# Identity turns on TensorE between the steps of a masked attention

## The chip, the cores and the metric

The kernel runs on one core of a Trainium2 chip. The metric is the device time of one launch in microseconds (us). TensorE is called PE below, VectorE DVE, ScalarE ACT, GpSimd POOL and the queue that issues the loads and stores SP.

## What is computed

Two decoder layers on 64 sequences of 64 tokens with 128 channels: causal self-attention, cross-attention, a mixture of experts, a second self-attention, then a masked cross-attention and a quantised feed-forward layer. The change lies in the masked cross-attention of the second layer. Cut to that:

```python
x = x + _L1_xattn_ref(_layernorm(x, axis=-1), ctx_1024, ctx_1024, mask_BxS2_ik1)
x = x + _L1_ffn_ref(_layernorm(x, axis=-1), ...)      # whole-tensor max -> int8 steps -> gate, up, down

def _L1_xattn_ref(query, key, value, attention_mask):
    scores = jnp.einsum('bqd,bkd->bqk', query, key) / math.sqrt(emb)
    causal = jnp.triu(jnp.ones((Tq, Tk), dtype=bool), k=1)
    scores = jnp.where(causal[None, :, :], neg_inf, scores)
    scores = jnp.where((attention_mask == 0)[:, None, :], neg_inf, scores)
    attn = jax.nn.softmax(scores, axis=-1)
    return jnp.einsum('bqk,bkd->bqd', attn, value)
```

## The kernel before

The 4096 tokens lie as 32 units of 128 rows in the SBUF tensor X. The program is a chain of phases with a barrier between them (narrow attention, routing plan, experts, wide attention, tail). The change is in the last one, `tail_phase` (line 1883), which holds the masked attention, the quantised feed-forward layer and the output. Every engine has its own instruction list there, written out for NB = 8 blocks of four units; the lists meet through semaphores that count blocks.

One block of the masked attention takes these steps. DVE takes layer-norm statistics (`statistics(0, nb)`, line 2382), POOL the power -1/2 (`power`, 2063, one 128x4 operation on L2067), DVE the centre (`centres`, 2395), ACT writes the normalised rows xn (`normalise`, 2256). PE turns xn (`transpose_x`, 2131), ACT copies the result to xnT (`evacuate_xT`, 2266), PE adds mask and scores in one bank (`scores`, 2139: two bf16 matmuls for the causal and the padding mask and 16 small ones), DVE takes the row maxima (`maxima`, 2403), ACT the exponentials E with their sums (`exponentials`, 2272), DVE the reciprocals of the sums (`reciprocals`, 2413), POOL multiplies (`normalise_e`, 2069). PE turns E (`transpose_e`, 2156), ACT copies it (`evacuate_e`, 2283), PE weighs the values (`weigh_values`, 2164), and DVE adds to X (`add_residual`, 2420). For each finished block the second layer norm follows: `statistics(1, nb)`, `power(1, nb)`, `centres(1, nb)`, the rows XN on POOL (`normalise`, 2075; ACT and DVE take parts of the last ones) and their largest magnitude (`magnitude_x`, 2433). After the last block one scale over all XN is found, for which PE is used twice (`whole_max`), and the feed-forward layer begins (`turn_xq`, `gate_up`).

The lists are staggered by hand. In its block `blk` PE runs scores(blk+1), transpose_e(blk), transpose_x(blk+2), weigh_values(blk). ACT runs evacuate_e(blk), exponentials(blk+1), evacuate_xT(blk+2), normalise(0, blk+3). DVE runs maxima(blk+1), centres(1, blk-2), statistics(0, blk+3), add_residual(blk-1), reciprocals(blk+1), magnitude_x(blk-3), centres(0, blk+3), statistics(1, blk-1), and in blocks 0 to 2 the quantising of the feed-forward weights (L2535 to L2551). POOL runs normalise(blk-2), power(0, blk+3), normalise_e(blk+1), power(1, blk-1).

The feed-forward weights use PE and ACT inside these blocks. After block 3 PE turns them into the two banks `T_ps[0]` and `T_ps[1]` (`transpose_weights`, 2183). At the end of its block 4 ACT copies both banks out (`evacuate_weights`, 2289: L2291 and three times L2294) and counts `wt_ready` to 2. Until then `T_ps[1]` holds data; before and after that nobody reads it until `turn_xq(1)`. PE's list for the phase begins with transpose_x(0), the wait for the padding mask, scores(0) and transpose_x(1) (lines 2223 to 2226); the loop over the blocks follows.

An earlier phase has a helper `keep_warm` (line 73) that multiplies the identity with itself; the wide attention begins with 90 of those (L1623, recorded as L76).

Of the kernel before, what the change touches and what calls it, by code (L numbers as in the profile page):

```python
# [7 lines left out]
P = 128  # L8
# [1874 lines left out]
def tail_phase(nc, k):  # L1883
# [12 lines left out]
    with ExitStack() as ctx:  # L1896
# [3 lines left out]
        def ps(name, shape, dt=F32):  # L1900
            return ctx.enter_context(nc.psum_tensor(f"{n}_{name}_ps", shape, dt))

        def sem(name):
            return nc.alloc_semaphore(f"{n}_{name}")
# [53 lines left out]
        T_ps = [ps(f"T{i}", [P, 1024], BF16) for i in range(2)]  # L1958
# [33 lines left out]
        wt_ready = sem("wt_ready")  # L1992
# [137 lines left out]
        def _(pe):  # L2130
            def transpose_x(nb):
                pe.wait_ge(xn_ready, nb + 1)
                if nb >= 1:
                    pe.wait_ge(xnT_ready, nb)
                for u in range(UB):
                    mm = nc.tensor.transpose(xT_ps[:, u * P:(u + 1) * P], xn[:, nb % 2, u, :], k.ident[:])
                mm.then_inc(xnT_ps, 1)

            def scores(nb):
                p = nb % 2  # L2140
                bank = S_ps[p]
                if nb >= 2:
                    pe.wait_ge(e_ready, nb - 1)
                nc.tensor.matmul(bank[:, 0:UB * T], k.causal_queries[0:T, :], k.causal_keys[0:T, 0:UB * T],
                                 start=True, stop=False)
                nc.tensor.matmul(bank[:, 0:UB * T], k.of_batch[:], pad[:, nb * UB * T:(nb + 1) * UB * T],
                                 start=False, stop=False)
                pe.wait_ge(ctx_in[nb % AHEAD], (nb // AHEAD + 1) * 32)
                pe.wait_ge(xnT_ready, nb + 1)
                for b in range(BB):  # L2150
                    half = slice(64 * (b % 2), 64 * (b % 2) + 64)
                    mm = nc.tensor.matmul(bank[half, (b // 2) * T:(b // 2 + 1) * T], xnT[:, p, b * T:(b + 1) * T],  # L2152
                                          ctxT[:, nb % AHEAD, b * T:(b + 1) * T], start=False, stop=(b >= BB - 2))
                mm.then_inc(s_ps, 1)

            def transpose_e(blk):
                if blk >= 1:
                    pe.wait_ge(et_ready, blk)
                pe.wait_ge(en_ready, blk + 1)
                for u in range(UB):  # L2160
                    mm = nc.tensor.transpose(ET_ps[0:T, u * P:(u + 1) * P], E[:, blk % 2, u, :], k.ident[:])  # L2161
                mm.then_inc(et_ps, 1)

            def weigh_values(blk):
                if blk >= 2:
                    pe.wait_ge(x_done, blk - 1)
                pe.wait_ge(et_ready, blk + 1)
                for b in range(BB):
                    half = slice(64 * (b % 2), 64 * (b % 2) + 64)
                    mm = nc.tensor.matmul(PV_ps[blk % 2][half, (b // 2) * C:(b // 2 + 1) * C], ET[:, b * T:(b + 1) * T],  # L2170
                                          ctxK[:, blk % AHEAD, b, :], start=True, stop=True)
                mm.then_inc(pv_ps, 1)
# [10 lines left out]
            def transpose_weights():  # L2183
                pe.wait_ge(wq_steps, 9)
                for c in range(2 * NC):
                    mm = nc.tensor.transpose(T_ps[0][:, c * P:(c + 1) * P], w_q[:, c // NC, c % NC, :], k.identb[:])
                mm.then_inc(wt_ps, 1)
                for c in range(NC):
                    mm = nc.tensor.transpose(T_ps[1][0:ROWS[c], c * P:(c + 1) * P], wd_q[:, c * P:c * P + ROWS[c]], k.identb[:])
                mm.then_inc(wt_ps, 1)  # L2190
# [21 lines left out]
            def down(blk, half=None):  # L2212
# [7 lines left out]
                                              wdT[0:ROWS[c], c, :], start=(c == 0), stop=(c == NC - 1))  # L2220
                mm.then_inc(d_ps, 1)

            transpose_x(0)
            pe.wait_ge(pad_ready, 1)
            scores(0)
            transpose_x(1)
            for blk in range(NB):
                if blk + 1 < NB:
                    scores(blk + 1)
                transpose_e(blk)  # L2230
                if blk + 2 < NB:
                    transpose_x(blk + 2)
                weigh_values(blk)
                if blk == 3:
                    transpose_weights()
# [503 lines left out]
```

## Time and profile before

| | us |
|---|---|
| three runs | 1138.29, 1139.36, 1139.67 |
| median | 1139.36 |
| profiled execution | 1139.23 |
| its span | 1137.4 |
| tail phase within the span | from 1004.7 |
| masked attention, to PE's last work in it | about 1061.2 |
| second layer norm done, scale search begins | about 1068.2 |

The span is the part of the profiled execution between its first and last instruction; 1.8 us lie around it. All positions below are us from the span's start. The profile's column PEclk gives the TensorE clock that was granted, in parts of full speed: 1.00 is 2.4 GHz and 0.50 is 1.2 GHz. A busy PE in this profile includes the time in which a matmul's result is under way, so it says little on how full the array is. A stage's waits show which engine is late there.

### The profile page before, as it was taken

To read this page: it belongs to the slowest core of one execution; us is meant where nothing else is said; L and a number is where in the kernel's file an instruction comes from. 1 tells how busy PE (TensorE), PEld (TensorE's weight loads), DVE (VectorE), ACT (ScalarE), POOL (GpSimd) and SP (SyncE) were. 2 spreads that over 40 slices of the span, in tenths; PEclk is the share of its full clock that TensorE was granted. 3 is DMA by queue.
4 is the path that set the end of the run, shared out by engine and by line. 5 is a ranking of instruction groups with operands and counts; after the bars stand their busy time and mean duration, and the time that the engine had idled before them with its cause. 6 is when DMAs were issued, how large, how long until landed. Compare 5 with 4: busy or idle time off the path is not lost. (4 is left out here: it accounts for less than half of the span.)

```text
span 1137.4 us, 38813 instructions
## 1 busy us (share of the span) xinstructions
PE 995.9 (88%) x14857; PEld 803.7 (71%) x14860; DVE 841.8 (74%) x2012; ACT 582.9 (51%) x1012; POOL 582.1 (51%) x731
## 2 busy tenths in 40 slices
PE   5999999999954699999995999999999999958464
PEld 2666666666642599999994888888888888845213
DVE  4878787888739234444425999999999999748698
ACT  3665656677630365666632444444444444446465
POOL 4233324444300323333315888888888887626524
PEclk9999999999965699999997999999999999966565
DMA  8200000100000141111210000000000000042002
GB/s 244 118 2 0 2 12 11 29 21 28 11 29 0 29 122 49 46 48 46 50 29 13 21 14 10 12 12 9 12 12 12 9 12 3 1 106 64 1 0 75
DMA packets 36828, 37.52 MB, mean 33 GB/s; under 512 B 7126, under 2 KB 31001, under 8 KB 36362
## 3 DMA queue, kind: packets, MB, share of 16 engines
q1 hardware_dynamic: 31562, 27.26, 7.9%
q0 software_dynamic: 4320, 8.86, 3.1%
q8 instruction: 50, 0.82, 0.3%
q10 hardware_dynamic: 866, 0.33, 0.1%
q14 instruction: 30, 0.25, 0.1%
HBM read 27.59 MB, written 8.85 MB: 32 GB/s over the span
## 5 line engine op out<-in xcount | busy, mean ns | idle before, releaser
L1324 POOL DMA_INDIRECT e_x<-xn_rows,e_where x71 | 67.4, 950 | 168.1 <-DVE e_where L1305 120.0
L366 POOL TENSOR_SCALAR n_KX<-n_KT,n_of_head 128x512 f32<-128x512 f32 x124 | 84.2, 701 | 121.9 <-ACT n_KT L607 85.1
L1294 DVE COPY e_y<-e_Y_ps 128x128 f32<-128x128 f32 x71 | 20.7, 292 | 114.2 <-PE e_Y_ps L1260 105.9
L766 DVE TENSOR_REDUCE n_row_max<-n_S_ps 128x16 f32<-128x1024 f32 x64 | 78.1, 1221 | 27.1 <-PE n_S_ps L457 27.1
L1463 POOL TENSOR_TENSOR a_E<-a_E,a_rsum 128x512 f32<-128x512 f32 x64 | 66.7, 1043 | 50.9 <-DVE a_rsum L1824 50.9
L671 ACT ACTIVATE n_ET<-n_ET_ps 128x1024 f32<-128x1024 f32 x64 | 65.5, 1024 | 46.4 <-PE n_ET_ps L467 45.6
L467 PEld LDWEIGHTS n_ET_ps<-ident,n_E 128*128 128x128 f32 x512 | 57.0, 141 | 34.9 <-issue 20.1
L770 DVE TENSOR_TENSOR n_E<-n_S_ps,n_row_max 128x1024 f32<-128x1024 f32 x64 | 78.4, 1225 | 2.9
L1250 PE MATMUL e_G_ps<-e_xT,e_gate_here 128*128 128x128 f32 x568 | 77.3, 280 | 1.2 <-ACT e_up_here L1211 0.9
L1260 PE MATMUL e_Y_ps<-m_down_w,e_hT 128*128 x568 | 76.5, 278 | 1.4 <-issue 1.2
L1710 ACT ACTIVATE a_OT<-a_VQ_ps 128x512 f32<-128x512 f32 x64 | 38.2, 597 | 75.9 <-PE a_VQ_ps L1605 75.9
L1250 PE MATMUL e_U_ps<-e_xT,e_up_here 128*128 128x128 f32 x568 | 76.7, 279 | 0.0
L467 PE MATMUL n_ET_ps<-ident,n_E 128*128 128x128 f32 x512 | 68.3, 276 | 8.1 <-ACT n_E L663 8.1
L663 ACT ACTIVATE n_E<-n_E 128x1024 f32<-128x1024 f32 x64 | 67.3, 1052 | 14.2 <-DVE n_E L770 14.2
L1222 ACT ACTIVATE e_silu<-e_G_ps 128x512 f32<-128x512 f32 x71 | 42.4, 597 | 59.3 <-PE e_G_ps L1250 49.5
L480 PEld LDWEIGHTS n_PV_ps<-n_VB,n_ET 128*64 128x64 f32 x2048 | 64.9, 138 | 10.6 <-issue 10.6
L1250 PEld LDWEIGHTS e_G_ps<-e_xT,e_gate_here 128*128 128x128 f32 x568 | 71.2, 197 | 1.6 <-ACT e_up_here L1211 1.1
L1696 ACT ACTIVATE a_E<-a_E 128x512 f32<-128x512 f32 x64 | 40.2, 628 | 62.2 <-DVE a_E L1813 62.2
L1260 PEld LDWEIGHTS e_Y_ps<-m_down_w,e_hT 128*128 128x128 f32 x568 | 70.1, 194 | 2.1 <-issue 2.1
L480 PE MATMUL n_PV_ps<-n_VB,n_ET 128*64 128x18 f32 x2048 | 71.3, 212 | 0.0
L1250 PEld LDWEIGHTS e_U_ps<-e_xT,e_up_here 128*128 128x128 f32 x568 | 70.8, 196 | 0.0
L907 POOL DMA_INDIRECT a_expert_rows<-slot_out,a_where x64 | 63.6, 994 | 11.8 <-issue 8.2
(291 smaller groups left out, 2695.7 us busy)
## 6 DMA issues: line engine op xcount, KB each, us to landing
slot_out<-e_y SPq DMA_DIRECT2D x71, 64.0 KB
X<-in_x SPq DMA_DIRECT2D x8, 256.0 KB, 5.6
n_ctxT<-in_ctxT SPq DMA_DIRECT2D x8, 256.0 KB, 3.1
m_gate_w<-in_L_ffn_gate_w SPq DMA_DIRECT2D x1, 2048.0 KB, 8.1
m_up_w<-in_L_ffn_up_w SPq DMA_DIRECT2D x1, 2048.0 KB, 13.5
m_down_w<-in_L_ffn_down_w SPq DMA_DIRECT2D x1, 2048.0 KB, 17.9
xn_rows<-n_xn SPq DMA_DIRECT2D x8, 256.0 KB
t_ctxT<-in_ctxT SPq DMA_DIRECT2D x8, 256.0 KB
```

The costliest lines, as they stand in the source:

```text
L366: last = nc.gpsimd.tensor_scalar(KX[:, p, :, h * T:(h + 1) * T], src, of_head[:, h:h + 1], 1.0, ALU.mult, ALU.mult)
L467: mm = nc.tensor.transpose(ET_ps[:, j * P:(j + 1) * P], E[:, u % 2, j * P:(j + 1) * P], k.ident[:])
L480: mm = nc.tensor.matmul(PV_ps[64 * b:64 * b + 64, j * VW:(j + 1) * VW], ET[:, u % 2, j * P + b * T:j * P + (b + 1) * T], VB[:, p, (2 * u + ...
L663: nc.scalar.activation(E[:, u % 2, :], E[:, u % 2, :], ACT.Exp, scale=1.0 if is_cross(blk) else float(D0) ** -0.5).then_inc(e_ready, 1)
L671: nc.scalar.activation(ET[:, u % 2, :], ET_ps[:], ACT.Copy).then_inc(et_ready, 1)
L766: nc.vector.tensor_reduce(row_max[:, u % 2, :], src, AX.X, ALU.max).then_inc(max_done, 1)
L770: nc.vector.tensor_tensor(E[:, u % 2, :].rearrange("p (j t) -> p j t", t=T), src, row_max[:, u % 2, :].unsqueeze(2).broadcast_to([P, H, T] ...
L907: nc.gpsimd.indirect_dma_start(out=k.expert_rows[:, p, i, u, :], out_offset=None, in_=k.slot_out, in_offset=bass.IndirectOffsetOnAxis(ap=k ...
L1250: mm = nc.tensor.matmul(out[:, c * P:(c + 1) * P], w[:, p, c * P:(c + 1) * P], xT[:, p, :], start=True, stop=True)
L1260: mm = nc.tensor.matmul(Y_ps[p][:, 0:C], hT[:, p, c * P:(c + 1) * P], down_w[:, bass.ds(e * F + c * C, C)], start=(c == 0), stop=(c == FC ...
L1324: nc.gpsimd.indirect_dma_start(out=x[:, j, :], out_offset=None, in_=k.xn_rows, in_offset=bass.IndirectOffsetOnAxis(ap=where[:, j, :], axis ...
L1463: nc.gpsimd.tensor_tensor(e, e, rsum[:, g % 2, :].unsqueeze(2).broadcast_to([P, GH * UB, T]), ALU.mult)\
```

## The change

PE gets a helper that transposes the bf16 identity into columns 0 to 127 of `T_ps[1]`. It runs 80 of these ahead of transpose_x(0), 8 ahead of the wait for the padding mask, 16 after transpose_x(1), and in each block except 3 and 4 twelve ahead of transpose_e and twelve ahead of weigh_values: 248 in all. Their result is read by nobody. In block 5, after scores(6), PE now waits until ACT has copied the weights out of `T_ps[1]` (`wt_ready` at 2) before the turns start again. Nothing is removed, and the other engines' lists are as before.

```diff
+            def turn_identity(count):
+
+                for _ in range(count):
+                    nc.tensor.transpose(T_ps[1][:, 0:P], k.identb[:], k.identb[:])
+
+            turn_identity(80)
             transpose_x(0)
+            turn_identity(8)
             pe.wait_ge(pad_ready, 1)
             scores(0)
             transpose_x(1)
+            turn_identity(16)
             for blk in range(NB):
                 if blk + 1 < NB:
                     scores(blk + 1)
+                if blk == 5:
+                    pe.wait_ge(wt_ready, 2)
+                if blk not in (3, 4):
+                    turn_identity(12)
                 transpose_e(blk)
                 if blk + 2 < NB:
                     transpose_x(blk + 2)
+                if blk not in (3, 4):
+                    turn_identity(12)
                 weigh_values(blk)
```

## Rows read from the trace of the kernel before

**Rows 1.** Stages: us, busy time of PE, PEld, DVE, ACT, POOL, granted clock, DMA share, GB/s.

```profile
1004.70:1017.60 12.90, 5.71 (x45) 3.72 (x45) 8.66 (x42) 6.69 (x22) 4.28 (x8) 0.54 0.79 198
1017.60:1030.10 12.50, 12.50 (x92) 9.62 (x92) 9.18 (x42) 8.67 (x32) 4.78 (x5) 0.50 0.33 95
1030.10:1049.20 19.10, 15.08 (x137) 10.23 (x135) 16.38 (x82) 12.43 (x47) 13.03 (x22) 0.68 0.20 56
1049.20:1061.20 12.00, 9.69 (x75) 7.01 (x74) 7.45 (x33) 4.55 (x21) 8.03 (x15) 0.50 0.01 3
1061.20:1068.20 7.00, 0.00 (x0) 0.00 (x0) 5.97 (x25) 3.53 (x7) 2.50 (x4) 0.50 0.00 0
```

**Rows 2.** Waits of DVE from 1004 to 1070: us in total, times, longest.

```profile
DVE t_rsum L2418 <- ACT t_E L2279: 4.2, 3, 1.5
DVE t_row_max L2407 <- PE t_S_ps L2152: 1.4, 2, 0.9
```

**Rows 3.** Timeline, blocks 0 to 2: start, us, engine, line, operation, count, idle before.

```profile
1017.58 1.06 PE L2161 MATMUL t_ET_ps<-ident,t_E 128*64 128x128 f32 x4 [0.76 <-POOL t_E L2072]
...
1021.91 0.36 DVE L2541 TENSOR_SCALAR t_w_q<-t_w_t 128x384 bf16<-128x384 f32 x1
...
1023.15 0.42 DVE L2407 TENSOR_REDUCE t_row_max<-t_S_ps 128x4 f32<-128x256 f32 x1 [0.88 <-PE t_S_ps L2152]
...
1030.10 0.15 DVE L2400 SCALAR_TENSOR_TENSOR t_centre<-t_mv,t_rstd 128x4 f32<-128x4 f32 x1
```

**Rows 4.** Timeline, blocks 5 and 6, around the copy of the weights.

```profile
1048.69 0.58 ACT L2294 ACTIVATE t_wdT<-t_T_ps 128x128 bf16<-128x128 bf16 x3
...
1049.16 0.59 ACT L2287 ACTIVATE t_ET<-t_ET_ps 64x512 f32<-64x512 f32 x1
...
1050.95 0.18 DVE L2418 RECIPROCAL t_rsum<-t_row_sum 128x4 f32<-128x4 f32 x1 [1.26 <-ACT t_E L2279]
...
1056.38 0.18 DVE L2418 RECIPROCAL t_rsum<-t_row_sum 128x4 f32<-128x4 f32 x1 [1.38 <-ACT t_E L2279]
```

**Rows 5.** Timeline of PE: the same work at either clock, and bf16 turns.

```profile
592.04 4.59 PE L76 MATMUL a_Y_ps<-identb 128*128 128x128 bf16 x76 [1.37 <-PEq L92]
597.13 0.34 PE L76 MATMUL a_Y_ps<-identb 128*128 128x128 bf16 x3 [0.49 <-issue]
...
1030.33 1.97 PE L2170 MATMUL t_PV_ps<-t_ctxK,t_ET 64*64 64x128 f32 x16
...
1036.48 1.09 PE L2170 MATMUL t_PV_ps<-t_ctxK,t_ET 64*64 64x128 f32 x16
...
1038.73 0.69 PE L2152 MATMUL t_S_ps<-t_ctxT,t_xnT 128*64 128x64 f32 x16
1040.42 0.60 PE L2161 MATMUL t_ET_ps<-ident,t_E 128*64 128x128 f32 x4 [1.01 <-POOL t_E L2072]
...
1046.53 1.03 PE L2161 MATMUL t_ET_ps<-ident,t_E 128*64 128x128 f32 x4 [0.86 <-POOL t_E L2072]
...
1072.50 0.58 PE L2197 MATMUL t_T_ps<-identb,t_xq 128*128 128x128 bf16 x4 [2.62 <-ACT t_xq L2305]
```

**Rows 6.** The first turn of the phase, and the work ahead of the clock's rise.

```profile
1009.32 1.11 PE L2136 MATMUL t_xT_ps<-ident,t_xn 128*128 128x128 f32 x4 [6.65 <-ACT t_xn L2262]
...
1032.87 1.12 PE L2152 MATMUL t_S_ps<-t_ctxT,t_xnT 128*64 128x64 f32 x16
1033.93 1.06 PE L2161 MATMUL t_ET_ps<-ident,t_E 128*64 128x128 f32 x4
1035.43 1.12 PE L2136 MATMUL t_xT_ps<-ident,t_xn 128*128 128x128 f32 x4 [0.44 <-ACT t_xn L2262]
```

**Rows 7.** Half-microsecond stretches in which the granted clock moved, columns as in Rows 1.

```profile
1005.50:1006.00 0.50, 0.00 (x0) 0.00 (x0) 0.47 (x5) 0.00 (x0) 0.00 (x0) 0.74 0.19 41
...
1036.00:1036.50 0.50, 0.50 (x5) 0.17 (x3) 0.49 (x2) 0.00 (x0) 0.27 (x1) 0.54 0.00 0
...
1043.00:1043.50 0.50, 0.50 (x12) 0.50 (x10) 0.50 (x4) 0.50 (x6) 0.41 (x1) 0.79 0.00 0
```

## The prediction

> **What bounds the kernel now.** I read the table of stages first. The change touches the masked attention only, from 1004.7 to 1061.2; in most of it the granted clock is 0.50, the lower of the two levels, 1.2 GHz [rows 1]. PE is busy for all 12.50 us of the stretch from 1017.6 to 1030.1, and that is the one stretch where it has no idle time [rows 1]. Then I read the waits of DVE, the engine that holds the phase together. In the whole attention it waits 4.2 us for ACT's exponentials, in three places, and 1.4 us for PE's scores, in two [rows 2]. So a faster PE can take only the waits on PE, and those on ACT as far as ACT waits for PE. From the first centre of the second layer norm at 1030.10 [rows 3] to the copy of the weights, DVE and POOL answer each other (statistics, power, centre, rows XN, power): DVE is busy 16.38 and POOL 13.03 of 19.1 us, PE has 4 us free [rows 1], and the two places where DVE waits for PE are outside this stretch. The last 7 us before the scale search use no PE [rows 1].
>
> **Prices.** At the higher level the identity multiplied by itself took 4.59 us for 76, 0.060 us each; four bf16 turns at the lower level took 0.58 us, of which about 0.26 is the tail of the last, so 0.107 each [rows 5]. I take these for a turn of the identity, which no row shows. Twelve cost 0.72 us at the higher and 1.28 us at the lower level. The real steps, higher against lower: the turn of E 0.60 and 1.03, the 16 scores 0.69 [rows 5] and 1.12 [rows 6], the 16 weighings 1.09 and 1.97 [rows 5]. The turn of xn is like that of E; for the two mask matmuls ahead of the scores I take no saving, and 0.6 us.
>
> **The beginning: 80, 8 and 16 turns.** PE stands idle until 1009.32 for the first xn [rows 6]. 80 turns from 1004.7 at 0.060 us last 4.83 us, to 1009.55: they hold the first real turn up by 0.23 us, which that turn, 0.45 us shorter at the higher level, gives back. In the trace of before the clock fell at 1005.7, after PE had stood idle for 3 us [rows 6, 7]. If it still falls there, and rises some 3.5 us later (as it rose at 1036.5, 3.6 us after the scores of 1032.87 began a dense stretch [rows 6, 7]), about 33 turns cost 0.107 us instead of 0.060, and the first turn starts 1.8 us late; less the 0.45 that is 1.4 us. The next 24 turns fit into waits for the padding mask, for the loads and for E (PE waited 0.76 us for E at 1017.58 [rows 3]) at the higher level and add up to 1.2 us at the lower. Bounds for the beginning: -0.2 to +1.4; I take +0.2, as the row nearest to a turn, the 76 products, ran at the higher level right after a pause of 1.4 us.
>
> **Blocks 0 to 2.** DVE was free at 1022.27 (1021.91 + 0.36) and got block 2's scores at 1023.15, after 0.88 us [rows 3]. At the higher level the turn of E at 1017.58 is over 0.43 us sooner, so ACT's copy, its exponentials and DVE's quantising behind them are 0.4 us sooner, and DVE is free at 1021.9. PE's weighing begins when it did (12 turns, 0.72 us, take what the two shorter turns of E and xn free) and ends 0.9 us sooner, and the scores are 0.4 us shorter: they are there 1.3 us sooner, at 1021.8. So the maxima come at 1021.9: **1.25 us gained**. What follows up to 1030.10 is DVE and POOL work in order, so the centre there moves as much. A block now has 0.72 x 2 of turns and some 3.6 us of real work, 5.0 us, less than the 6.4 us that DVE and POOL need per block (three in the 19.1 us [rows 1]). If the clock stayed low, it would be 1.28 x 2 more on a PE that is already full: a loss of about 2.6 us a block.
>
> **Blocks 3 and 4** get no turns. In the trace of before the clock, once high, fell at 1043.3 in these very blocks with only real work to do [rows 7], so I expect it low again before block 5.
>
> **Block 5: the added wait.** This is where the change costs. Before, PE turned E of block 5 at 1046.53 [rows 5], while ACT copied the weights until 1049.27 (1048.69 + 0.58), and ACT's copy of that turn followed at 1049.16 without a gap [rows 4]. Now PE may go on only after 1049.27: queued behind the wait are 12 turns, the turn of E, the turn of xn, 12 more turns and the weighing. PE has been idle some 4 us, so they start at the lower level: 0.1 + 1.28 + 1.06 = 2.44 us until ACT can copy, where it copied 0.1 us before the end of the weights. ACT idles, exponentials(6) come 2.5 us later, and DVE's reciprocal, at 1050.95 = 1.7 after the weights in the trace of before [rows 4], comes at about 4.25. Then PE: turn of xn to 3.1, 12 turns to 4.4, weighing to 5.3 if the clock has risen (6.1 if not), scores to 6.5, 12 turns to 7.0, turn of E to 7.6, ACT's copy and exponentials (0.6 + 1.2), reciprocal at 9.4. Before it came at 1056.38, 7.1 after the weights [rows 4]: 2.3 us late. With the rise 1 to 2 us later it is 2.8 to 3.4 us, without one about 5.3. Had the clock been high from the first, it would be 0.5 us. The rest, to 1068.2, is DVE, POOL and ACT in order and moves along; the turns of block 7 end before E arrives. Bounds 0.5 to 5.3; I take 2.7, since after such idle time nothing in the rows keeps the clock up, and dense work does raise it.
>
> **After the attention** PE stands idle for 7 us in both kernels [rows 1], so no higher clock is carried into the feed-forward layer. The other engines' queues, SP's loads too, are passed by nothing.
>
> **Sum.** +0.2 - 1.25 + 2.7 = +1.65 us on the execution of 1139.23 us (span 1137.4 and 1.8 around it): 1140.9, which is 0.1 below the median's 1139.36 + 1.65 = 1141.0. I forecast 1141.0, 0.14% up: no change within 0.2% (2.3 us), about what a measurement of this kernel can tell from none.
>
> **A rule that speaks against the change.** The clock rose at 1036.5 [rows 7] after the scores of 1032.87, the four turns of E at 1033.93 and the four of xn at 1035.43 [rows 6]: some 2 of the 3 busy us ahead of the rise were transposes. The stretch from 1017.6, with weighings among them, was denser and had no rise [rows 1]. The Trainium skill, page "TensorE: Matmul & The Clock Gate", section "Part 4: PE-mode transpose", says the opposite: transposes do not count as busy for the clock in the same way, so that the full clock does not come on. By that rule the sum would be the second rival's. The trace leans against the rule, though it shows fp32 transposes and no long run of bf16 ones.
>
> **Rivals.**
> 1. *The wait in block 5 costs little.* For it: if the turns of blocks 0 to 2 leave the clock high for long, or the turn of E starts sooner than I think. At the higher level the sum is +0.0 - 1.25 + 0.5 = -0.8: 1138.5. With no cost at all, blocks 5 to 7 would gain their own wait on ACT's exponentials of 1.38 us [rows 4] as well: -2.6, 1136.8. Against it: ACT must wait 1.5 us for the turns and the turn of E even at the higher level.
> 2. *Transposes of the identity do not raise the clock at all* (slower side). Place: everywhere; it decides if the granted clock stays at 0.50 from 1006 to 1061. Price: +3.4 us at the turn of E of block 0 (63 of the 80 turns at 0.107 put the first real turn 3.1 us late, the next 24 hold it up a little more), about 2.8 to the end of block 2, where PE is full, and 6.6 in blocks 5 to 7 (5.3 as above, 1.3 for the turns ahead of block 7's weighing): +12.8, 1152.
> 3. *The clock rises at the beginning but not in blocks 5 to 7* (slower side). Half of their real work is weighings, and the dense stretch with such work from 1017.6 to 1030.1 left the clock low [rows 1]. It decides if block 6 still runs at 0.50. Price: 6.6 in place of 2.7: +5.5, 1144.8.
> 4. *PE is not fed fast enough.* After its first 76 products the row of 592.04 breaks up: the last 14 take about 7 us, with "issue" ahead of them [rows 5]. If the turns past the 76th come so slowly (0.5 us each), the first real turn is 2 us late; most of that reaches E: +1 to +2 on the sum, 1142.5.
>
> **How the numbers follow.** Forecast as summed (1140.4 to 1142.0) 0.48, of which 0.08 lies above 1141.6, the bound of 0.2%. Rival 1: 0.13 at 1138.5 and 0.08 at 1136.8. Rival 2: 0.06. Rival 3: 0.16. Rival 4: 0.09, two thirds of it above the bound. Faster 0.08; slower 0.08 + 0.06 + 0.16 + 0.06 = 0.36; the same 0.56. The range leaves out rival 2 and the lower half of rival 1: 1138.0 to 1145.5.
>
> **What would show it.** Granted clock 1.00 from about 1009 to 1030; DVE's wait for the scores of block 2 gone; the centre of 1030.10 about 1.2 us earlier; an idle PE ahead of the first turns of block 5 ending with ACT's L2294; ACT idle some 2.5 us after it; the scale search (1068.2) 1 to 3 us later. The forecast is wrong if the clock in blocks 5 to 7 is high from their first turn, if it never rises, or if the centre at 1030.10 does not move.

## The result and the profile after

The changed kernel takes 1141.95 us in the median where the kernel before takes 1138.97 in the same runs: ratio 1.0027, 95% interval 1.0018 to 1.0037, so 3.1 us (2.1 to 4.2) slower. Two of its twenty runs took 1438.62 and 1802.05 us, at granted clocks of 0.73 and 0.76 where the others had 0.92 to 0.93, and the ratio leaves them out. Compared a second time it was 1.0018 (1.0008 to 1.0029), 2.1 us (0.9 to 3.3) slower. The forecast was 1.65 us up, 1141.0, in a range of 1138.0 to 1145.5: the time lies in the range, on the side that the sum pointed to. The interval of the first comparison lies above 1.65, that of the second holds it. By the bound of 0.2% (2.3 us) the first comparison says slower, the second no difference, and each interval reaches across the bound; no difference had 56 in 100 and slower 36.

The profiled execution of the changed kernel took 1140.23 us with a span of 1138.4 us, 1.0 us more than before. It is one of its faster ones; a second profile, below, is slower. The phase begins with DVE's first statistics at 1004.44 (before: 1004.73), so positions of the two profiles are compared from there. The masked attention and the second norm are over when the scale search begins, DVE's first maximum over all. Before:

```profile
1068.12 0.16 DVE L2458 TENSOR_REDUCE t_all_max<-t_x_max 128x1 f32<-128x8 f32 x1
```

and after:

```profile
1069.80 0.16 DVE L2472 TENSOR_REDUCE t_all_max<-t_x_max 128x1 f32<-128x8 f32 x1
```

From the phase's beginning it is 63.39 us before and 65.36 after.

The stages, in the columns and at the places of [rows 1]:

```profile
1004.70:1017.60 12.90, 11.39 (x159) 10.20 (x156) 8.25 (x41) 6.75 (x22) 4.06 (x7) 0.87 0.75 195
1017.60:1030.10 12.50, 12.04 (x170) 10.11 (x170) 10.46 (x52) 9.77 (x40) 5.84 (x9) 1.00 0.34 101
1030.10:1049.20 19.10, 13.94 (x122) 10.40 (x122) 15.65 (x74) 11.29 (x39) 13.30 (x22) 0.57 0.18 56
1049.20:1061.20 12.00, 11.59 (x143) 10.09 (x143) 5.45 (x26) 4.58 (x20) 5.34 (x10) 0.82 0.00 1
1061.20:1068.20 7.00, 0.34 (x7) 0.10 (x2) 5.84 (x26) 1.87 (x5) 3.85 (x7) 0.68 0.00 0
```

In the second stage the granted clock is 1.00 in place of 0.50, and DVE, ACT and POOL get more done in it: that is the gain. In the fourth DVE falls from 7.45 to 5.45 busy us and POOL from 8.03 to 5.34 while PE is busier: that is the loss.

Where the granted clock moved, half-microsecond stretches and one longer one, in the same columns (compare [rows 7]):

```profile
1005.50:1006.00 0.50, 0.50 (x10) 0.50 (x8) 0.40 (x5) 0.00 (x0) 0.00 (x0) 0.64 0.47 131
1006.00:1008.50 2.50, 2.50 (x26) 2.50 (x25) 1.33 (x9) 1.17 (x3) 1.54 (x4) 0.50 0.88 248
1009.00:1009.50 0.50, 0.50 (x11) 0.50 (x10) 0.00 (x0) 0.00 (x0) 0.34 (x1) 0.94 0.59 156
1032.50:1033.00 0.50, 0.41 (x4) 0.36 (x4) 0.50 (x4) 0.50 (x2) 0.00 (x0) 0.95 0.60 131
1053.00:1053.50 0.50, 0.50 (x10) 0.50 (x8) 0.50 (x4) 0.00 (x0) 0.06 (x1) 0.57 0.00 0
```

It fell at 1005.6 among the first turns, rose at 1009.1, held until 1033.0, where the turns had stopped, and rose again at 1053.4, after the first work of block 5.

The timeline at the beginning and in blocks 0 to 2, as [rows 3, 6]:

```profile
1004.44 6.25 PE L2226 MATMUL t_T_ps<-identb 128*128 128x128 bf16 x80 [2.06 <-PEq L92]
...
1010.53 0.61 PE L2136 MATMUL t_xT_ps<-ident,t_xn 128*128 128x128 f32 x4
...
1017.77 0.63 PE L2161 MATMUL t_ET_ps<-ident,t_E 128*64 128x128 f32 x4 [0.75 <-POOL t_E L2072]
...
1021.66 0.36 DVE L2555 TENSOR_SCALAR t_w_q<-t_w_t 128x384 bf16<-128x384 f32 x1
...
1021.93 0.42 DVE L2421 TENSOR_REDUCE t_row_max<-t_S_ps 128x4 f32<-128x256 f32 x1
...
1028.88 0.16 DVE L2414 SCALAR_TENSOR_TENSOR t_centre<-t_mv,t_rstd 128x4 f32<-128x4 f32 x1
```

The row maxima of block 2 follow DVE's quantising with no wait, where they waited 0.88 us, and the first centre of the second norm comes 24.44 us after the phase's beginning instead of 25.37. And block 5, as [rows 4]:

```profile
1047.41 0.58 ACT L2308 ACTIVATE t_wdT<-t_T_ps 128x128 bf16<-128x128 bf16 x3
...
1048.04 1.46 PE L2226 MATMUL t_T_ps<-identb 128*128 128x128 bf16 x12 [2.56 <-ACT t_wdT L2308]
1049.30 1.06 PE L2161 MATMUL t_ET_ps<-ident,t_E 128*64 128x128 f32 x4
...
1050.39 0.59 ACT L2301 ACTIVATE t_ET<-t_ET_ps 64x512 f32<-64x512 f32 x1 [2.40 <-PE t_ET_ps L2161]
...
1052.18 0.18 DVE L2432 RECIPROCAL t_rsum<-t_row_sum 128x4 f32<-128x4 f32 x1 [3.76 <-ACT t_E L2293]
...
1058.06 0.18 DVE L2432 RECIPROCAL t_rsum<-t_row_sum 128x4 f32<-128x4 f32 x1 [1.59 <-ACT t_E L2293]
```

PE waits 2.56 us for ACT's last copy of weights, turns the identity at the lower clock, then E; ACT stands idle 2.40 us, and DVE's wait for the exponentials grows from 1.26 to 3.76 us.

### The profile page after: what moved, and what is told of

Read it like the earlier page. It is cut to its first block and busy times, and to the rows that moved or that the text cites. A ratio compares the mean times of both kernels' runs of the same rounds, so it can differ in the third digit from the quotient of the medians.

```text
span 1138.4 us, 39311 instructions
## 1 busy us (share of the span) xinstructions
PE 1001.2 (88%) x15107; PEld 814.5 (72%) x15108; DVE 842.1 (74%) x2012; ACT 582.8 (51%) x1012; POOL 580.8 (51%) x731
```

## The experiments

All are read the same way. The table gives, from each profile, the time from DVE's first statistics of the phase to the first centre of the second norm (end of the early blocks), to the reciprocals of blocks 6 and 7, and to the scale search, in us, and the ratio of the runs to those of the kernel before on the same chip. A dozen is one `turn_identity(12)`. Each kernel has one profile; the intervals of the runs reach about 1 us to either side, so differences of a few tenths are read from the profiles alone.

| kernel | centre | reciprocals 6 | reciprocals 7 | scale search | ratio (95% interval) |
|---|---|---|---|---|---|
| before | 25.37 | 46.22 | 51.65 | 63.39 | |
| changed | 24.44 | 47.74 | 53.62 | 65.36 | 1.0027 (1.0018 to 1.0037) |
| changed, again | 26.15 | 49.46 | 54.88 | 66.62 | 1.0018 (1.0008 to 1.0029) |
| early turns only | 23.97 | 44.77 | 50.20 | 61.93 | 0.9997 (0.9986 to 1.0009) |
| wait and late turns only | 25.37 | 48.73 | 54.67 | 66.41 | 1.0024 (1.0013 to 1.0035) |
| wait only | 25.39 | 47.50 | 52.94 | 64.68 | 1.0015 (1.0003 to 1.0026) |
| changed, weights copied earlier | 24.45 | 45.25 | 50.68 | 62.42 | 0.9989 (0.9976 to 1.0001) |
| before, weights copied earlier | 25.38 | 45.04 | 50.95 | 62.68 | 0.9992 (0.9984 to 1.0001) |
| changed, wait behind the turn of E | 25.27 | 46.10 | 53.61 | 65.35 | 1.0015 (1.0003 to 1.0027) |
| early turns, weights copied earlier | 24.44 | 44.10 | 50.01 | 61.75 | 0.9986 (0.9975 to 0.9997) |
| turns of blocks 0 to 2 only | 25.41 | 46.20 | 51.64 | 63.37 | 0.9991 (0.9982 to 1.0001) |
| the same as two lines up, fuller beginning | 24.35 | 44.01 | 49.91 | 61.65 | 0.9983 (0.9971 to 0.9994) |

From the reciprocals of block 7 to the scale search it is 11.73 to 11.74 us in every line.

**Early turns only.** The loop's two conditions become `blk < 3`, and the wait goes:

```diff
-                if blk == 5:
-                    pe.wait_ge(wt_ready, 2)
-                if blk not in (3, 4):
+                if blk < 3:
                     turn_identity(12)
                 transpose_e(blk)
...
-                if blk not in (3, 4):
+                if blk < 3:
                     turn_identity(12)
                 weigh_values(blk)
```

> Only the turns of the beginning (80, 8, 16) and of blocks 0 to 2; none later, and so no wait in block 5. Theory (the loss is the added wait of block 5 and what is queued behind it): the scores of block 2 come before DVE is free, the centre that stood at 1030.10 comes 1.2 us sooner, nothing is lost later: 1.0 us faster than before (0.999). Rival A (the beginning costs, since the clock falls while the 80 turns run): 1 us slower or worse. Rival B (the turns of blocks 5 to 7 cost, not the wait): as the theory, 1 us faster.

Measured: the profile has the gain, 1.40 us at the centre and 1.46 at the scale search, as the theory had it. The runs show a gain of 0.3 us (from 1.6 faster to 1.0 slower): less than the profile, without excluding it. So the early turns can gain 1.4 us; how much of it other profiles have is taken up under "The beginning" below.

**Wait and late turns only.** The turns of the beginning go, the loop's conditions become `blk > 4`, the wait stays.

> Only the added wait of block 5 and the turns of blocks 5 to 7; none at the beginning or in blocks 0 to 2. Theory: ACT's exponentials of block 6 come 2.5 us later relative to the copy of the weights, the one after it 2.3 to 3.4: 2.7 to 3.4 us slower than before (1.0027). Rival A (the loss is at the beginning): within 1 us of before.

Measured: 2.7 us slower (1.5 to 4.0) in the runs, 3.02 us at the scale search. The loss is there without anything at the beginning; rival A falls.

**Wait only.** No turns anywhere:

```diff
             for blk in range(NB):
                 if blk + 1 < NB:
                     scores(blk + 1)
+                if blk == 5:
+                    pe.wait_ge(wt_ready, 2)
                 transpose_e(blk)
```

> The added wait of block 5 alone; PE turns no identity anywhere. Theory: behind the wait stand the turn of E (1.06 us at the lower clock), the turn of xn and the weighing, so the next reciprocals come 1.2 and then 1.5 us later: 1.5 us slower (1.0013), so that wait and turns each make about half of the 2.7. Rival B (the turns of blocks 5 to 7 cost, the wait does not): within 0.4 us of before.

Measured: 1.7 us slower (0.3 to 3.0), 1.28 us at the reciprocals of block 6 and 1.29 at the scale search. The timeline:

```profile
1048.61 0.58 ACT L2301 ACTIVATE t_wdT<-t_T_ps 128x128 bf16<-128x128 bf16 x3
...
1049.25 1.06 PE L2161 MATMUL t_ET_ps<-ident,t_E 128*64 128x128 f32 x4 [3.61 <-ACT t_wdT L2301]
...
1050.34 0.59 ACT L2294 ACTIVATE t_ET<-t_ET_ps 64x512 f32<-64x512 f32 x1 [1.15 <-PE t_ET_ps L2161]
```

The turn of E, which PE had done during ACT's copies, now stands behind them, and ACT idles 1.15 us. With the experiment above: of the 3.0 us of the late part the wait makes 1.3 and the turns 1.7.

**Changed, weights copied earlier.** This takes away what makes PE wait:

```diff
+                if blk == 3:
+                    evacuate_weights()
                 if blk + 3 < NB:
                     normalise(0, blk + 3)
...
-                if blk == 4:
-                    evacuate_weights()
```

> The changed kernel, with ACT copying the weights in its block 3, ahead of the normalising, where it stands idle for the centre, instead of at the end of block 4; the added wait of block 5 is then over before PE comes to it. Theory: the 1.25 us of blocks 0 to 2 stay, the loss of 2.7 is gone, and ACT has 1.2 us less to do ahead of its copy of block 5's turn: 2.0 to 3.5 us faster than before (0.997 to 0.998). Rival B (the turns of blocks 5 to 7 cost by themselves): no better than 0.5 us faster.

Measured: 1.3 us faster (from 2.7 faster to 0.1 slower), 0.97 us at the scale search: the wait's loss is gone, but the profile has neither the 2.0 to 3.5 us of the theory nor the 0.5 at most of rival B, and the runs exclude neither. The profile says why:

```profile
1050.42 1.46 PE L2226 MATMUL t_T_ps<-identb 128*128 128x128 bf16 x12
...
1051.67 1.06 PE L2161 MATMUL t_ET_ps<-ident,t_E 128*64 128x128 f32 x4
...
1052.77 0.59 ACT L2301 ACTIVATE t_ET<-t_ET_ps 64x512 f32<-64x512 f32 x1 [1.06 <-PE t_ET_ps L2161]
```

ACT is now done with its own work earlier, and the 12 turns at the lower clock put the turn of E 1.25 us later; ACT idles for it. So the late turns cost on their own account, in the direction of rival B: 0.67 us at the scale search against the same kernel without them ("early turns, weights copied earlier"), which is nearly all that the earlier copy gives.

**Before, weights copied earlier.** The same move of `evacuate_weights` in the kernel before.

> The kernel before, with ACT's copy of the weights moved from the end of its block 4 to its block 3, ahead of the normalising; no turns and no wait. Theory: ACT's copy of block 5's turn of E no longer stands behind 1.2 us of weights, the reciprocals of block 6 come 1.0 to 1.2 us sooner and the rest with them: 1.0 us faster than before (0.9991). Rival (ACT's block 3 has no free time for it): within 0.3 us of before, or slower.

Measured: 0.9 us faster (from 1.8 faster to 0.1 slower), 1.18 us at the reciprocals of block 6, 0.70 at those of block 7 and 0.71 at the scale search. The profile speaks against the rival, the runs don't exclude it. ACT copies the weights where it had waited for the centre, and its copy of block 5's turn of E follows the normalised rows at once.

**Changed, wait behind the turn of E.** The wait moves behind the turn of xn, and block 5's first dozen goes:

```diff
-                if blk == 5:
-                    pe.wait_ge(wt_ready, 2)
-                if blk not in (3, 4):
+                if blk not in (3, 4, 5):
                     turn_identity(12)
                 transpose_e(blk)
                 if blk + 2 < NB:
                     transpose_x(blk + 2)
+                if blk == 5:
+                    pe.wait_ge(wt_ready, 2)
                 if blk not in (3, 4):
                     turn_identity(12)
                 weigh_values(blk)
```

> The changed kernel, with the wait of block 5 and its turns only between the turn of xn and the weighing; the turn of E goes first as in the kernel before. Theory (what costs is what stands behind the wait, the turn of E above all): the reciprocals of block 6 keep the 1.4 us gained, the weighing of block 5 is 0.8 us later than before, and the 12 turns of block 6 cost up to 1.3 us where the clock is still low: 0.5 us faster to 0.8 us slower than before, so some 2 us better than the changed kernel. Rival (turns in blocks 5 to 7 cost wherever they stand): 2 us slower or more.

Measured: 1.7 us slower (0.3 to 3.1), 1.96 at the scale search. Hardly any of the early gain is there in this profile: the centre comes only 0.10 us sooner. From the centre to the reciprocals of block 6 it is 20.83 us (before 20.85), as expected, but to those of block 7 it is 28.34 (before 26.28). So the result is near the rival's 2 us, which the runs don't exclude. The expectation was wrong on the clock:

```profile
1050.04 1.46 PE L2226 MATMUL t_T_ps<-identb 128*128 128x128 bf16 x12
1051.43 1.97 PE L2170 MATMUL t_PV_ps<-t_ctxK,t_ET 64*64 64x128 f32 x16
...
1055.03 1.46 PE L2226 MATMUL t_T_ps<-identb 128*128 128x128 bf16 x12
1056.29 1.06 PE L2161 MATMUL t_ET_ps<-ident,t_E 128*64 128x128 f32 x4
1057.14 1.49 PE L2226 MATMUL t_T_ps<-identb 128*128 128x128 bf16 x12
```

and the half microsecond of the rise, in the columns of [rows 1]:

```profile
1059.00:1059.50 0.50, 0.50 (x12) 0.50 (x10) 0.32 (x2) 0.15 (x2) 0.06 (x1) 0.90 0.00 0
```

PE has no gap from 1050.04 on and still runs all of this at the lower level; the rise came at 1059.1, nine us later, where the changed kernel had it 5.4 us after its turns began (1048.04 to 1053.4). Two dozens at the lower clock lie on PE's path here: the first holds the weighing up by 1.39 us, the second the turn of E by 1.26.

**Changed, again.** The same kernel, for a second profile.

> The changed kernel once more, for another profile: how far the places at which the clock falls and rises move its stages. Theory: from the phase's begin to the scale search 63.4 us before, 65.4 us in the first profile; the beginning moves it by 0 to 1.4, block 5 by 2.2 to 3.4: 64.2 to 66.8 us here, and 2 to 3 us slower than before in the runs (1.002 to 1.003).

Measured: 2.1 us slower (0.9 to 3.3), 3.23 us at the scale search, inside the expected 64.2 to 66.8. The late part, from the centre to the reciprocals of block 7, is 28.73 us (before 26.28, first profile 29.18). The early part differs more: the centre is 0.78 us later than before, not 0.93 sooner.

```profile
1005.58 4.63 PE L2226 MATMUL t_T_ps<-identb 128*128 128x128 bf16 x80 [2.06 <-PEq L92]
1010.17 0.66 PE L2136 MATMUL t_xT_ps<-ident,t_xn 128*128 128x128 f32 x4
...
1012.68 0.28 PE L2144 MATMUL t_S_ps<-causal_keys,causal_queries 64*128 64x256 bf16 x1 [1.41 <-DVE t_pad L2572]
...
1014.21 1.74 PE L2226 MATMUL t_T_ps<-identb 128*128 128x128 bf16 x16
...
1017.87 1.12 PE L2152 MATMUL t_S_ps<-t_ctxT,t_xnT 128*64 128x64 f32 x16 [1.27 <-DMA t_ctxK<-in_ctxK]
1018.93 1.46 PE L2226 MATMUL t_T_ps<-identb 128*128 128x128 bf16 x12
1020.18 1.06 PE L2161 MATMUL t_ET_ps<-ident,t_E 128*64 128x128 f32 x4
```

The clock around the 16 turns, in the columns of [rows 1]:

```profile
1014.00:1014.50 0.50, 0.50 (x9) 0.49 (x8) 0.02 (x1) 0.09 (x1) 0.40 (x1) 0.89 1.16 221
```

Here the 80 turns ran at the higher level throughout, but PE then waited 1.41 us for the padding mask and the clock fell at 1014.4, among the 16 turns. The scores of block 1 waited for their loads until 12.29 us after the phase's beginning (10.98 before), and behind them 12 turns at the lower clock, 1.25 us, held up the turn of E: 14.60 us after the beginning, where it was at 12.85.

**Early turns, weights copied earlier.** The two edits that gained, together.

> The turns of the beginning and of blocks 0 to 2 alone, no wait, and the weights copied in ACT's block 3. Theory: the two gains add, 1.4 from the early turns and 1.0 from the copy, less up to 0.5 where the clock falls in the beginning: 2.0 to 2.4 us faster than before (0.998). Rival (both shorten the same wait): no more than 1.4 us.

Measured: 1.6 us faster (0.3 to 2.8), 1.64 us at the scale search, which is 0.93 for the early turns in this profile (the clock fell at 1005 here) and 0.71 for the copy. In the profiles they add, as the theory had it, to less than its 2.0 to 2.4; the runs by themselves don't exclude the rival's 1.4.

**Turns of blocks 0 to 2 only.** As "early turns only", with the 80, 8 and 16 taken out.

> The turns of blocks 0 to 2 alone: none at the beginning, none after block 2, no wait. Theory: they start at the lower level on a PE that has no idle time there, so each dozen costs up to 1.3 us until the clock rises; the centre that was 20.4 us after the first statistics of the second norm's stage (25.37 us from the phase's begin) comes 0 to 1.5 us later than before instead of 0.9 to 1.4 sooner: 0 to 1.5 us slower than before. Rival (the beginning's turns bring nothing): as with them, 0.3 to 1.4 us faster.

Measured: nothing at the centre (25.41) and at the scale search (63.37); 0.9991 (0.9982 to 1.0001) in the runs, which doesn't part the two. In the profile the first dozens ran at the lower level, and the turn of E of block 0 came 0.98 us late, from the loads and the dozen ahead of it; what blocks 1 and 2 gained paid for that. That the early gain needs the clock up before block 0 rests on this one profile: the runs don't part this kernel from "early turns only" (0.9997) either.

**Fuller beginning.** "Early turns, weights copied earlier" with `turn_identity(72)`, `(30)` and `(36)` in place of 80, 8 and 16.

> The early turns with the weights copied in ACT's block 3, and the beginning filled anew: 72, 30 and 36 turns in place of 80, 8 and 16, so that PE is idle less while it waits for the padding mask and for the loads. Theory (the early gain is lost where the clock falls during those waits): the clock stays high from the beginning's rise to block 2, the centre at 25.37 us comes 0.9 to 1.4 us sooner in every profile: 2.0 to 2.5 us faster than before, and at least as fast as with 80, 8 and 16. Rival (more turns only hold the real work up): slower than with 80, 8 and 16 by 0.5 us or more.

Measured: 1.9 us faster than before (0.7 to 3.3), 1.74 at the scale search, where the theory had 2.0 to 2.5. It is the fastest kernel of the study by its ratio and faster than both kernels of the change; from the one with 80, 8 and 16 (0.9986) it can't be told. In its profile the clock was high from 1008.8 to 1032.7, but so it was with 80, 8 and 16 in the first profile of the changed kernel (1009.1 to 1033.0): that the fuller beginning holds the clock is not shown.

Turning into columns of `T_ps[1]` that hold no weights, with no wait at all, was not tried: PE would write the bank while ACT reads it.

## Why the prediction was nearly right, and what was mis-sized

**What bounds.** Right. The gain came only where DVE waited for PE [rows 2], and from 1030.10 on DVE and POOL set the pace: from the first centre to the end of ACT's copy of the weights it is 19.17 us before (44.54 less 25.37) and 19.11 after, with a PE at either clock.

**The prices.** Right: 80 turns in 4.63 us at the higher clock are 0.058 each (0.060 taken from [rows 5]); a dozen at the lower one holds a turn of E up by 1.25 to 1.26 us (1.28 taken).

**The beginning.** The term was +0.2 with bounds of -0.2 and +1.4. The first turn came 1.5 us late (6.09 us after the phase's beginning, before 4.59), as for a clock that falls at 1005.7, and 0.48 of that reached the turn of E in block 0 (13.33 against 12.85). In the second profile 1.75 us reached it. That is beyond the bound, which had taken a fall of the clock during the 80 turns or in the waits after them, but no later loads with a dozen at the lower clock behind them. The term was too small.

Six profiles above have the 80, 8 and 16. The turn of E in block 0 came 0.00 us late in one (early turns only), 0.48 in three, 1.03 in one (wait behind the turn of E) and 1.75 in one, 0.70 in the mean. The centre came 1.40, 0.93, 0.92, 0.93 and 0.10 us sooner and once 0.78 later: 0.58 sooner in the mean. So the 1.40 of "early turns only" is the best case of six, in part luck.

The later loads are no chance alone, and the prediction had put SP's loads at nothing ("passed by nothing"). Before, SP came to the loads of block 1 so:

```profile
1009.76 0.43 SPq L2046 DMA_DIRECT2D t_clip<-in_L_ffn_clips  x1
1010.24 0.43 SPq L2037 DMA_DIRECT2D t_ctxT<-in_ctxT  x1
```

and in the changed kernel:

```profile
1009.35 1.54 SPq L2046 DMA_DIRECT2D t_clip<-in_L_ffn_clips  x1
1010.93 0.49 SPq L2037 DMA_DIRECT2D t_ctxT<-in_ctxT  x1
```

In the five kernels without turns at the beginning SP starts on these loads 5.23 to 5.54 us after the phase's beginning, in six of the seven with them 6.27 to 7.10; in the seventh (fuller beginning, 5.22) the first of them takes 1.12 us to issue in place of 0.43. In all seven, and in none of the five, a packet of an instruction queue (q8, 0.02 MB) moves 3.5 to 5.5 us after the beginning. Over its whole span this queue has 50 packets in a kernel without turns, 51 with 72 turns and 52 with 176 to 248. So the longer list of PE probably brings the later loads; no run tests that by itself.

**Blocks 0 to 2.** -1.25 forecast; -1.40 with early turns only, and -0.93 in the changed kernel, which is -1.41 and the 0.48 of the beginning; in its second profile +0.78, which is -0.97 and 1.75.

**Block 5.** +2.7 forecast with bounds of 0.5 and 5.3; +2.90, +2.45 and +3.02 (wait and late turns only). The steps hold one by one: reciprocals of block 6 4.19 us after the weights (4.25 forecast), of block 7 10.07 (9.4 with an early rise, up to 10.5 with a later one); the clock rose 5.4 us after 1047.99, the end of the copy, where 4.4 was the early case. The wait by itself is 1.3 us, the turns behind it 1.7.

**The rest** moved along, as forecast: 11.74 us from the last reciprocals to the scale search in both. In the first profile 0.3 us of an earlier beginning and 0.7 us of the feed-forward layer hide part of the loss: 1.97 - 0.3 - 0.7 = 1.0. The 0.7 can't be put down to the change: from the scale search to the end of the span it is 68.6 to 69.6 us over the twelve profiles.

**Sum.** 0.48 - 1.41 + 2.90 = 1.97 us in the first profile and 3.23 in the second, for a forecast of 1.65. What was mis-sized is the beginning's term: 0.48 and 1.75 us for +0.2. It was taken from the one fall of the clock that the trace of before happened to show, and it had no later loads in it. The early part of the six profiles and the late part of the three give 2.8 - 0.6 = 2.2 us in the mean, an estimate that lies in both intervals of the runs.

**The rivals.** The second, that such turns don't raise the clock, is out: from 1006.0 to 1008.5 PE did nothing but turn the identity, at 0.50, and at 1009.1 the clock rose. By the rule of the Trainium skill ("TensorE: Matmul & The Clock Gate", "Part 4: PE-mode transpose") it would not have; the measurement decides, for bf16 transposes in a long run. The third, no rise in blocks 5 to 7, did not occur in the changed kernel, but nearly did with the wait behind the turn of E (rise at 1059.1). So the clock can stay low through nine us of dense work there; that the weighings are the reason, as this rival supposed, is not shown. The fourth, a PE that isn't fed, did not show: 80 turns in one row without a break. The first is out: block 5 cost 2.5 to 3.0 us in three profiles. Its better case, that blocks 5 to 7 gain once the wait costs nothing, did not come either: with the weights copied earlier the late turns cost 0.67 us.

## What to carry to other kernels

Work that only keeps the clock up held nothing up here where its engine kept ahead of the others at the higher clock (blocks 1 and 2), and a turn cost nearly double (0.105 us for 0.058) at the lower clock on an engine that was full: price it at the lower one, behind every wait that it follows, and look whether other queues move when an engine's list gets longer. A wait added to protect a buffer costs all that stands behind it in the list; first see whether what is waited for can be done earlier (ACT's copy into its idle time was worth 0.7 us with no turns at all). And a stage that depends on where the clock falls needs more than one profile: two of the same kernel differed by 1.3 us here.

## What the runs showed of the hardware

A run of identity transposes alone took the granted clock from 1.2 to 2.4 GHz in the beginning of the phase (0.50 from 1006.0, 1.00 from 1009.1). The same kernel lost it at 1005.6 in one profile and at 1014.4 in another, at different places of its work. In blocks 5 to 7 the rise came 5.4 and 4.5 us after the first turn in the two profiles of the changed kernel, 5.5 with the wait and late turns only and 4.5 with the weights copied earlier, but 9.1 with the wait behind the turn of E; why is open. And a list of PE that was longer at the phase's beginning went with loads that SP issued 0.7 us later or more, in seven profiles of seven.
